# Filler matmuls at the waits of all four transformer stages of a conv-attention-experts kernel

## The edit

The helper that issues the fillers no longer asks for the image. The numbers at its seven call sites stay: 2 and 11 in `project`, 3 and 10 in `stacks`, 26, 22 and 3 in `mixture`, 77 in all for an image.

```diff
             def keep_awake(c, n):
 
-                for _ in range(n if c == B - 1 else 0):
+                for _ in range(n):
                     pe.matmul(PE[:, :], ident16[:, :], sel[:, 0:512], start=True, stop=True)
```

## The computation

```python
x = x + conv_block(_gn(x))            # qkv, depthwise 3x3, offsets and mask, bilinear gather
                                      # of K2 = 9 taps for G = 4 groups, softmax over taps, projection
t = _to_tokens(x)
t = t + attention(_ln_t(t))           # scores = q @ k * scale; softmax; @ v; projection
t = t + experts(_ln_t(t))             # router softmax, top 2 of 8, weighted sum of expert outputs
x = _from_tokens(t, x)
```

## Where the time went without the edit

| What | Value |
|---|---|
| time, median of 3 runs | 1653.1 us (1649.09 to 1653.41) |
| profiled execution: own time, span | 1652.29 us, 1650.5 us |
| busy: PE, DVE, ACT, POOL | 1018.7, 1023.8, 430.0, 1038.2 us |
| granted TensorE clock, mean | 0.706 of full speed |
| gathers (L358): number, mean of one, next behind it in the chain | 1056, 955 ns, 1.25 us later |
| POOL's wait for a freed slot (DVE L1146) | 54.0 us in 10 waits |
| PEclk 987 to 1009, 1009 to 1041, 1170 to 1205 us | 0.56, 0.62, 0.51 |
| PEclk 1486 to 1497, 1519 to 1607, 1607 to 1651 us | 0.61, 0.88, 0.74 |
| gathers issued 836 to 987, 1041 to 1170, 1205 to 1348 us | 121, 85, 105 |

### One profiled run, no edit

The page is one execution under the profiler, slowest core; times in us unless marked ns, Lnnn a source line. Parts: engine busy times, 40 slices in busy tenths (PEclk is TensorE's granted clock), DMA queues, the critical chain, the costliest instruction groups (busy, mean ns, idle before and its releaser), DMA issues.

```text
span 1650.5 us, 13176 instructions
## 1 busy us (share of the span) xinstructions
PE 1018.7 (62%) x4405; PEld 438.0 (27%) x4405; DVE 1023.8 (62%) x1348; ACT 430.0 (26%) x699; POOL 1038.2 (63%) x1080
## 2 busy tenths in 40 slices
PE   3877875677439476734347745588547746107877
PEld 1535432343125221112221102343311103004213
DVE  5326678347664688567478745757578854934637
ACT  2323313222023232320132322121222321004451
POOL 7077777777777766777777777765666777740000
PEclk9987887878659567765565766588565765557797
DMA  3113222322222211212222121221211222210000
GB/s 140 56 55 115 59 56 55 117 55 56 61 54 84 85 46 47 56 53 56 59 53 54 55 56 51 61 49 44 50 43 47 56 55 54 61 30 1 0 1 7
DMA packets 69883, 90.53 MB, mean 55 GB/s; under 512 B 46400, under 2 KB 47424, under 8 KB 69568
## 3 DMA queue, kind: packets, MB, share of 16 engines
q0 software_dynamic: 33792, 69.27, 15.8%
q1 hardware_dynamic: 10880, 17.31, 3.0%
q10 hardware_dynamic: 25152, 3.15, 1.2%
HBM read 76.56 MB, written 13.11 MB: 54 GB/s over the span
## 4 chain that ended last, share of the span: by engine, by line
PE 26%; POOL 25%; DVE 25%; issue 17%; ACT 5%; DMA 1%; ACTq 0%; POOLq 0%; SPq 0%; DVEq 0%
POOL arena L358 25%; DVE arena L1189 4%; PE PA L884 3%; DVE pmax L1245 3%; DVE arena L1187 2%; DVE arena L1166 2%; DVE arena L1169 2%; PE PB L905 2%; DVE arena L1268 2%; PE PC L707 2%; PE PC L937 1%; PE PA L707 1%; PE PA L670 1%; PE PA L792 1%; DVE arena L1140 1%
## 5 line engine op out<-in xcount | busy, mean ns | idle before, releaser
L358 POOL DMA_INDIRECT arena<-neighbourhoods,arena x1056 | 1008.4, 955 | 421.3 <-issue 367.3
L543 ACT ACTIVATE arena<-PC 128x512 f32<-128x512 f32 x256 | 142.7, 596 | 255.5 <-PE PC L937 254.1
L1245 DVE TENSOR_REDUCE pmax<-PA 128x1 f32<-128x512 f32 x256 | 165.8, 687 | 51.4 <-PE PA L884 51.2
L884 PE MATMUL PA<-arena 96*128 96x512 bf16 x256 | 129.7, 530 | 97.6 <-DVE pmax L1245 55.4
L1166 DVE TENSOR_TENSOR arena<-arena,desk 128x2304 f32<-128x2304 f32 x32 | 81.7, 2554 | 143.6 <-issue 110.7
L937 PE MATMUL PC<-arena 99*128 99x512 bf16 x256 | 112.3, 485 | 88.5 <-ACT arena L543 74.5
L670 PE MATMUL PA<-const,arena 128*64 128x128 f32 (+1 forms) x128 | 27.8, 392 | 196.3 <-DVEq L1393 63.2
L1189 DVE TENSOR_REDUCE arena<-arena 128x64 f32<-128x2304 f32 x32 | 128.3, 4009 | 1.1
L1140 DVE TENSOR_TENSOR arena<-PA,arena 128x1024 f32<-128x1024 f32 x48 | 58.8, 1225 | 101.6 <-PE PC L792 89.4
L905 PE MATMUL PB<-arena 128*32 128x512 f32 x512 | 89.0, 782 | 6.7 <-ACT ov L538 5.5
L792 PE MATMUL PA<-arena 32*128 32x512 f32 x192 | 67.4, 784 | 29.1 <-DVE arena L1140 22.8
(11 more groups left out here) (239 smaller groups left out, 1598.1 us busy)
## 6 DMA issues: line engine op xcount, KB each, us to landing
arena<-neighbourhoods,arena POOLq DMA_INDIRECT x1056
neighbourhoods<-arena SPq DMA_DIRECT2D x8, 1280.0 KB, 5.3
arena<-taps_in SPq DMA_DIRECT2D x1, 2768.0 KB, 11.8
whole_entries<-arena ACTq DMA_DIRECT2D x12, 128.0 KB, 2.3
arena<-whole_entries ACTq DMA_DIRECT2D x24, 64.0 KB, 2.4
const<-consts_in SPq DMA_DIRECT2D x1, 1084.0 KB, 9.4
y_out<-arena SPq DMA_DIRECT2D x4, 256.0 KB, 2.7
arena<-select_in SPq DMA_DIRECT2D x1, 768.0 KB, 13.2
```

The costliest lines, as they stand in the source:

```text
L358: pool.indirect_dma_start(out=nbr[:, h, j, :], out_offset=None, in_=tables[b], in_offset=bass.IndirectOffsetOnAxis(ap=slot[:, h, j:j + 1], ...
L543: act.activation(PT[:, (u * T + m) % RING, :], t_bank[m % 2], ACT.Exp).then_inc(s["probs_ready"], 1)
L884: pe.matmul(s_bank[i % 2], qs[0:KS, q:q + P], ks[0:KS, k:k + 512], start=True, stop=True)\
L1245: V.tensor_reduce(pmax[:, i:i + 1], s_bank[i % 2], AX.X, ALU.max).then_inc(s["max_ready"], 1)
```

## A guess before measuring

Bound in turn by GpSimd's gathers and, where GpSimd waits for a slot, the chain VectorE - TensorE - ScalarE. Terms of 3.2, 3.1 and perhaps 1 us, about 7 us in sum, gave 1646.5 us, range 1641 to 1652.

## On the chip

The kernel now needs 1.0% less time.

The kernel became faster: 1635.95 us (median of 4 runs, 1635.63 to 1636.28) against 1653.16 us (median of 4 runs of the kernel before). The ratio is 0.9898, with a 95% interval of 0.9883 to 0.9914.

The account below looks back on a forecast made before the run.

Parts of the forecast that it names:

- Which stretches are hidden: GpSimd's gapless gathers, about 623 to 1107 and 1265 to 1467 us, hide image 0's and 2's mixtures, image 1's projection and stacks.
- Image 1's mixture: First reciprocal to the end of the router's matmuls: on the path, 3.2 us less, judged by image 3's 19.3 us.
- Image 2's projection and stacks: Output projection to first stack: on the path, 3.1 us less, from 26.1 us to image 3's 23.0.
- Image 0: Perhaps 1 us less in its projection; nothing in its stacks, with only three fillers close ahead.
- Nothing elsewhere: Stretches without new fillers: the sum of about 7 us held no term for them.
- The other side: Fillers staying at the low clock outlast waits by 2 to 4 us at each mixture: about 1659 us; slower 0.06.

## Afterwards

### Why the kernel got faster, and why the prediction was too small

**The main cause.** The fillers, matmuls on constants whose result nobody reads, raise TensorE's clock, and real matmuls behind them then run at 2.4 GHz and not at 1.2. In image 2's projection and stacks the granted clock went from 0.55 to 0.77 of 2.4 GHz, the query and the key matmuls (L846) from 3.75 and 3.43 us to 1.95 and 1.73 us, and the stretch from 49.6 to 44.6 us. This accounts for some 11 of the 17.2 us gained; the rest lies in stretches without new fillers on their path. That it is the clock is shown by a run with the same number of fillers of 32 columns instead of 512: the clock in this stretch stayed at 0.53, L846 took as long as before, and the kernel took 1654.03 us where the kernel before takes 1653.8. The Trainium skill, "TensorE: Matmul & The Clock Gate", section "Part 1: The HAM clock gate", says that TensorE's default is the lower clock and that activity lifts it; the trace agrees, with 0.77 behind the long fillers and 0.53 behind the short ones. Fillers are no guarantee: with fillers in the projection and stacks of images 0 and 2 alone, image 2's L846 took 3.67 and 3.41 us in the trace, and its stretch still only 46.4 us, as other matmuls in it ran faster.

**Which stretches are hidden: the forecast was right.** It held that GpSimd, which issues gathers at 1.25 us each, hides image 0's mixture, image 1's projection and stacks and image 2's mixture, and that image 1's mixture, image 2's projection and stacks and perhaps image 0's projection lie open. With fillers only in the projection and stacks of images 0 and 2 and in image 1's mixture the kernel took 1635.38 us, the whole gain; with fillers in the hidden ones alone 1649.48 us, 0.2% less than before. There image 1's projection and stacks shrank by 6.3 us, and VectorE still waited for the gather four tiles later, until 988.3 us against 987.1.

**Image 1's mixture, forecast at 3.2 us:** about right. From the first reciprocal to the router's matmuls it lost 3.3 us; 1.1 us of it went back just ahead, where the last matmuls of the attention met the lower clock (the first two of L914 took 1.71 us instead of 0.86), so the stretch lost 2.3 us (2.5 us as a mean over all traces).

**Image 2's projection and stacks, forecast at 3.1 us:** a term mis-sized by a misread row; it measured 5.0 us, 4.8 us as a mean. The forecast took image 3, which had its fillers already, as the measure of what image 2 would become, and ended image 3's stretch at a chain row of L869 that writes PC. That is the second stack; the first writes PA and stood on no chain row. It starts at 1507.48 us in the timeline of the kernel before, 1.2 us ahead of the row that was taken (1508.68 us):

```profile
1507.48 1.20 PE L869 MATMUL PA<-arena,sel 128*96 128x512 bf16 x4 [2.67 <-DVE arena L1234]
1508.48 1.91 PE L869 MATMUL PC<-arena,sel 128*96 128x512 bf16 x4
```

By the right row image 3 takes 1507.48 - 1485.70 = 21.8 us, 4.3 us less than image 2's 26.1. With fillers in image 2's projection and stacks alone, image 2 took just that: 1198.36 - 1176.58 = 21.8 us. The full change took 21.2 us. There image 2's projection matmuls (L676) also met the higher clock, 2.18 us instead of 3.66, while the transposes behind them (L670) met the lower one, 1.9 us where image 3's take 1.0. Why L676 is fast in some traces is open: TensorE had stood idle for 11.7 us ahead in the full change and for 12.0 us with image 2's fillers alone, where L676 took 3.66 us.

**Image 0, forecast at 1 us for the projection and nothing for the stacks:** the wrong way round. The projection did speed up (its matmuls by 1.7 us), but VectorE's next two sampled tiles waited for their gathers (3.9 and 21.0 us), which took that up: in both kernels VectorE began the second of them 2.6 us after its last gather was issued. The stacks, forecast at nothing because only three fillers stand close ahead, lost 3.1 us: not in L846, which stayed at 3.75 us, but behind the ten later fillers. Those even outlasted their wait and let the first stack start 0.7 us later in its stretch, and then the stack and score matmuls ran at the higher clock sooner. TensorE's groups there from 570 to 589 us, before:

```profile
L884 PE MATMUL PA<-arena 96*128 96x512 bf16 x15 | 6.4, 481 | 2.4 <-DVE arena L1237 1.7 <-DVE pmax L1245 0.5
L869 PE MATMUL PC<-arena,sel 128*96 128x512 bf16 x16 | 5.9, 505 | 0.0
```

and after:

```profile
L884 PE MATMUL PA<-arena 96*128 96x512 bf16 x16 | 5.4, 378 | 3.2 <-DVE arena L1237 1.7 <-DVE pmax L1245 1.5
L869 PE MATMUL PC<-arena,sel 128*96 128x512 bf16 x16 | 4.1, 378 | 0.0
```

The forecast asked only what the matmuls named in its rows would save, not how far the clock stays up behind them.

**Nothing elsewhere: wrong.** The forecast let every stretch without new fillers keep its length. Of the 16.7 us between the two traces, 10.4 us lie in the three open stretches and 6.3 us outside them: 2.9 us in the interpolated taps of image 3 (taps that matmuls compute instead of a gather), whose clock rose from 0.76 to 0.78; 2.0 us in image 3's own stages at the end, 0.78 to 0.80; the rest mostly ahead of image 0's stacks, where the stream of gathers began 2.2 us earlier (83.0 against 85.2 us), before any new filler. So the forecast's terms of 3.2, 3.1, 1 and 0 us came out as 2.3, 5.0, nothing and 3.1 us, and 6.3 us came for which it had no term. (Its terms add up to 7.3 us, which gives 1645.8 us and not the 1646.5 that it stated.) The lengths of stretches without fillers are not fixed. Over ten traces, with the same instructions each time, the interpolated taps took 113.8 to 118.1 us, and the clock in them was 0.78 at the short end and 0.73 at the long one, though not in strict order between (0.75 at 115.5 us, 0.76 at 116.7); the end took 180.4 to 183.5 us.

**What stays open.** Fillers in image 0's, image 1's or image 2's open stretch alone gained 2.5, 2.0 and 6.1 us by the ratios; in images 0 and 2 10.1 us, in images 1 and 2 8.4 us. The pairs add up. All three together would then give 10.6 us, by the intervals of the three runs some 4 us more or less, but gave 17.9 us (12.9 to 22.7 by its interval), as the full change gave 17.2 us; so the excess is only just clear of the noise. The traces put it into the stretches without fillers. In that of all three together, whose span is 15.2 us shorter, 10.7 us lie in the open stretches, 2.3 us in the end at a clock of 0.80, 1.2 us in the interpolated taps at 0.75 (0.76 before), and 1.2 us ahead of image 0's stacks. Whether all three together bring that about or merely meet it, and whether another edit that shifts the timing would lose it, no run here settles.

**The other side did not come.** The forecast feared fillers that stay at the low clock and outlast their waits by 2 to 4 us at each mixture, 6 us in all, though it had itself put two of the three mixtures behind gathers. In image 1's mixture the clock was 0.74 with fillers and 0.60 without. Where fillers did outlast a wait on the path, ahead of image 0's first stack, that stack started 0.7 us later in its stretch.

### What to carry to other kernels

Fillers pay where matmuls at the lower clock lie between waits and the chain of engines, not a stream of gathers, sets the next release; with fillers in the hidden stretches alone the gain was 0.2%, with fillers in the open ones alone 1.1%. When a stage that already has the trick serves as the measure for one that has not, compare the same instruction by the tile it writes, and count all that runs behind the fillers while the clock is still up. Expect stretches without any change to differ by some us from one trace to the next, and do not book that as the change's own without a run that shows it.

### What the runs showed of the hardware

A stretch with no change on its path can come back to the same length in different kernels: the interpolated taps took 113.8 us in two traces at a clock of 0.78, 116.7 us in two at 0.76, and 118.0 to 118.1 us in three at 0.73; the other three took 114.2, 115.4 and 115.5 us. What decides which length comes is not shown. The Trainium skill, "TensorE: Matmul & The Clock Gate", section "Part 1: The HAM clock gate", calls the number of matmuls at the lower clock variable from run to run; by that rule one kernel's time spreads, and the runs agree, with 1648 to 1656 us for the kernel before, at a mean granted clock of 0.708 in the fastest run and 0.695 in the slowest.

A filler of 512 columns stands in the trace at a median of 379 ns and at most 635 ns; one of 32 columns, in image 2's projection and stacks, at a mean of 195 ns. The short ones were a sixteenth of the columns at half of the recorded time, and left the clock where it was.
